# One transformer layer on one core: the second chunk's turns grouped and partly read by ScalarE, four squares ahead of four normalisations, the feed-forward weights turned by DMA

## What was changed

Four things are changed. In the plan, T 3 of chunk 1 comes ahead of the last but one V of chunk 0, one T comes after it, and the last V of chunk 0 moves two steps on, behind scores of chunk 1; units 2 and 4 of chunk 1 are read out by ScalarE, and VectorE's second normalisation of chunk 0 with the preparation of chunk 2 follows that last V. ScalarE normalises blocks 4 and 5 after the squares of blocks 2 and 3 instead of before them. Twelve of TensorE's idle transposes ahead of the attention are gone. The three W are gone: six DMA transposes in the third quarter of the last chunk write the turned weights, and VectorE scales the up half in place at M.

```diff
-WARM = [36, 24, 12]
+WARM = [36, 24]
...
-        if n >= LAG and n - LAG not in (last0 - 1, last0):
+        if n >= LAG and n - LAG != last0 - 1:
...
-            plan += [("V", n - 1), ("V", n)] + [("T", 1, k) for k in left_1]
+            plan += [("T", 1, k) for k in left_1[:-1]] + [("V", n - 1), ("T", 1, left_1[-1])]
...
-        if c == NCH - 1 and n in (first[c] + 53, first[c] + 55, first[c] + 57):
-            plan.append(("W", (n - first[c] - 53) // 2))
...
-        BY_ACT = [("T", 0, UNITS[j]) for j in (1, 3)]
+        BY_ACT = [("T", 0, UNITS[j]) for j in (1, 3)] + [("T", 1, UNITS[j]) for j in (2, 4)]
...
+                    if (c, i) == (NCH - 1, 2):
+
+                        sp.wait_ge(w_quant, NPIECE)
+                        sp.wait_ge(v_ready, NCH)
+                        for m in (2, 3, 0, 1):
+                            cols = slice(F * m, F * (m + 1))
+                            sp.dma_start_transpose(wguT[:, cols].rearrange("p (k t) -> p k t", t=128),
+                                                   wq[:, cols]).then_inc(up_turned if m >= 2 else w_turned, 16)
+                        for dt in range(2):
+                            sp.dma_start_transpose(wpT[:, :, 128 * dt:128 * (dt + 1)],
+                                                   wq[:, F * (4 + dt):F * (5 + dt)]).then_inc(w_turned, 16)
...
-                if pb < 2:
+                if pb == 1:
                     normal_pair()
-                    if pb:
-                        normal_pair()
+                    normal_pair()
...
                             normalise(0, 0)
-                            if c == 1:
-                                normalise(0, 1)
-                                squares(2)
-                                rope_a(2)
-                                rope_b(2)
...
+                        dve.wait_ge(up_turned, 2 * 16)
+                        up = wguT[:, 2 * F:4 * F]
+                        nc.vector.tensor_scalar(up, up, hscale[:, 0:1], None, ALU.mult).then_inc(w_turned_out, 1)
...
-                            if i == RATIO - 1 and 0 < c < NCH - 1:
+                            if i == RATIO - 1 and c < NCH - 1:
                                 normalise(c, 1)
+                            if i == RATIO - 1 and c == 0:
+                                squares(2)
+                                rope_a(2)
+                                rope_b(2)
...
-                keep_warm(WARM[2])
...
-                            pe.wait_ge(turned_out_act, 2)
+                            pe.wait_ge(turned_out_act, 2 * (c + 1))
...
-                pe.wait_ge(w_turned_out, 3)
+                pe.wait_ge(w_turned_out, 1)
+                pe.wait_ge(w_turned, 4 * 16)
...
-                                ins = mm(pp[:, 2 * (n % 2) + half, :], wguT[:, a, F * half + 128 * ht:F * half + 128 * (ht + 1)],
+                                ins = mm(pp[:, 2 * (n % 2) + half, :], wguT[:, 128 * (2 * (F // 128 * half + ht) + a):128 * (2 * (F // 128 * half + ht) + a + 1)],
```

More of the change, by code:

```diff
@@ L141, in layer_kernel @@
         wT = qkv[:, :].bitcast(bf16)
-        wguT = wT[:, 0:2 * 2 * F].rearrange("p (a h) -> p a h", a=2)
+        wguT = wT[:, 0:2 * 2 * F]
         wpT = wT[:, 4 * F:4 * F + (F // 128) * C].rearrange("p (h c) -> p h c", c=C)
@@ L249, in layer_kernel @@
         w_quant = sem("w_quant")
-        w_turned, w_turned_out = sem("w_turned"), sem("w_turned_out")
+        up_turned, w_turned, w_turned_out = sem("up_turned"), sem("w_turned"), sem("w_turned_out")
         rm_scores, rm_done = sem("rm_scores"), sem("rm_done")
@@ L275, in layer_kernel @@
         users = []
-        t_no = o_no = w_no = 0
-        BY_ACT = [("T", 0, UNITS[j]) for j in (1, 3)]
+        t_no = o_no = 0
+        BY_ACT = [("T", 0, UNITS[j]) for j in (1, 3)] + [("T", 1, UNITS[j]) for j in (2, 4)]
         for e in plan:
@@ L295, in layer_kernel @@
                 users.append((e, (maxima_out, 1)))
-            elif e[0] == "W":
-                w_no += 1
-                users.append((e, (w_turned_out, w_no)))
         SLOT = {u: k % 3 for k, (u, _) in enumerate(users)}
@@ L1182, in project_and_attend @@
                 pe.wait_ge(qkv_ready, FIRST_Q)
-                keep_warm(WARM[2])
                 for e in plan:
                     kind = e[0]
-                    if kind in "TOWMQ":
+                    if kind in "TOMQ":
                         if FREED[e]:
```

## The computation

```python
def reference(x, Wq, bq, Wk, bk, Wv, bv, Wo, bo, alpha, w_gate_up, w_proj):   # x: (1, 2048, 256) f32
    xn = (x - mean(x)) / sqrt(var(x) + 1e-5)
    q = (xn @ Wq + bq)            # 16 heads of 16
    k, v = xn @ Wk + bk, xn @ Wv + bv     # 4 groups of 16, each used by 4 heads
    q_hat, k_hat = q / (norm(q) + 1e-6), k / (norm(k) + 1e-6)
    q_r, k_r = rope(q_hat * alpha * 4), rope(k_hat)
    attn = softmax(where(causal, q_r @ k_r.T / 4, -inf))
    a = (attn @ v) @ Wo + bo
    gate, up = split(xn @ ternary(w_gate_up).T)      # w_gate_up: (2048, 256)
    h = silu(gate) * up
    f = rms_norm(h) @ ternary(w_proj).T              # w_proj: (256, 1024)
    return x + a + f
```

## The kernel as it stood

| what | us |
|---|---|
| time of the profiled execution | 419.13 |
| its span | 417.4 |
| TensorE busy | 377.6 (90%) |
| ScalarE busy | 334.2 (80%) |
| VectorE busy | 277.4 (66%) |
| GpSimd busy | 138.5 (33%) |
| exponentials, ScalarE L633, 272 of 1.13 us each (they overlap) | 252.4 busy, 16.6 idle before them |
| ScalarE's read-out of one turned unit, L334 | 1.01 |
| VectorE's read-out of one, L334 | 0.68 |
| DMA transpose, issue to landing | 3.0 (median of 16) |

### Profiler output for the unedited kernel

How to read it: one execution, slowest core, us unless ns; L and a number is a source line. 1 busy time by engine, 2 the same in 40 slices (tenths; PEclk the granted TensorE clock), 3 DMA queues, 4 the chain that set the end, 5 groups by cost and what they waited for, 6 DMA issues and landing times.

```text
span 417.4 us, 7494 instructions
## 1 busy us (share of the span) xinstructions
PE 377.6 (90%) x2866; PEld 151.6 (36%) x2866; DVE 277.4 (66%) x582; ACT 334.2 (80%) x428; POOL 138.5 (33%) x194
## 2 busy tenths in 40 slices
PE   5888877999999998989999899899899799999995
PEld 5566224223222321211222211212133466666664
DVE  5789998996234079994032999995423956666764
ACT  2486895997899889999998999999997466656570
POOL 5830475242220223041400702402003354555450
PEclk9999999999999999999999999999999999999999
DMA  7500011000460001138000102110000000101011
GB/s 171 158 2 0 3 52 52 1 2 0 102 127 26 2 0 39 39 82 147 0 27 2 50 27 75 40 63 2 27 2 25 0 2 2 52 2 51 2 51 55
DMA packets 27947, 16.26 MB, mean 39 GB/s; under 512 B 18561, under 2 KB 25348, under 8 KB 27908
## 3 DMA queue, kind: packets, MB, share of 16 engines
q1 hardware_dynamic: 27456, 15.47, 14.2%
q10 hardware_dynamic: 452, 0.28, 0.2%
HBM read 6.30 MB, written 2.10 MB: 20 GB/s over the span
## 4 chain that ended last, share of the span: by engine, by line
PE 38%; ACT 33%; issue 13%; DVE 9%; POOL 3%; SPq 2%; DMA 1%; ACTq 0%; DVEq 0%
ACT probs L633 32%; PE pp L1302 12%; PE pp L1245 8%; PE pp L1310 6%; PE pp L1224 5%; POOL probs L510 3%; PE pp L1155 3%; PE pp L1095 2%; DMA x<-in_L_attn_x_dram 1%; SPq L383 1%; DVE yden L875 1%; PE pp L1283 1%; PE pp L1265 1%; DVE stacks L1055 1%; PE pp L1123 0%
## 5 line engine op out<-in xcount | busy, mean ns | idle before, releaser
L633 ACT ACTIVATE probs<-pp 128x1024 f32<-128x1024 f32 x272 | 252.4, 1134 | 16.6 <-PE pp L1224 16.5
L1245 PE MATMUL pp<-probs,vst 128*32 128x512 f32 (+3 forms) x1280 | 146.3, 539 | 8.6 <-POOL probs L510 8.5
L510 POOL TENSOR_SCALAR_AFFINE_SELECT probs<-probs 128x256 f32<-128x256 f32 (+1 forms) x112 | 56.5, 522 | 217.3 <-ACT probs L633 215.4
L1224 PE MATMUL pp<-stacks 64*128 64x512 f16 (+3 forms) x640 | 97.7, 351 | 13.9 <-ACT probs L633 4.8
L1224 PEld LDWEIGHTS pp<-stacks 64*128 64x128 f16 x640 | 24.6, 93 | 135.5 <-ACT probs L633 114.1
L539 POOL TENSOR_TENSOR probs<-probs 128x512 f32<-128x512 f32 x27 | 40.9, 1513 | 37.2 <-ACT probs L656 37.2
L1302 PE MATMUL pp<-xh,qkv 128*128 128x512 f16 x128 | 48.5, 379 | 0.0
L1302 PE MATMUL pp<-xl,qkv 128*128 128x512 f16 x128 | 48.5, 379 | 0.0
L1245 PEld LDWEIGHTS pp<-probs,vst 128*32 128x32 f32 x1280 | 27.0, 108 | 54.8 <-issue 37.9
L647 ACT ACTIVATE probs<-pp 128x512 f32<-128x512 f32 x32 | 19.1, 597 | 33.7 <-PE pp L1302 33.5
L1050 DVE TENSOR_TENSOR probs<-probs,pp 128x512 f32<-128x512 f32 x32 | 21.9, 685 | 20.3 <-ACT probs L647 17.4
(11 more groups left out here) (154 smaller groups left out, 372.9 us busy)
## 6 DMA issues: line engine op xcount, KB each, us to landing
x<-in_L_attn_x_dram SPq DMA_DIRECT2D x4, 512.0 KB, 5.1
w<-in_L_ffn_w_gate_up_dram SPq DMA_DIRECT2D x8, 256.0 KB, 2.7
ynum<-yraw SPq DMA_DIRECT2D x16, 128.0 KB, 2.7
yden<-yraw SPq DMA_DIRECT2D x16, 128.0 KB, 2.9
out_dram<-x SPq DMA_DIRECT2D x3, 512.0 KB, 3.0
w<-in_L_ffn_w_proj_dram SPq DMA_DIRECT2D x4, 256.0 KB, 2.7
wqkv<-in_L_attn_Wq_dram SPq DMA_DIRECT2D x1, 256.0 KB, 4.3
wo<-in_L_attn_Wo_dram SPq DMA_DIRECT2D x1, 256.0 KB, 5.4
```

The costliest lines, as they stand in the source:

```text
L510: nc.gpsimd.affine_select(out=d, in_=d, compare_op=ALU.is_ge, fill=0.0, base=0, pattern=[[0, d.shape[1]], [1, BLK]], channel_multiplier=-1 ...
L633: nc.scalar.activation(probs_v[:, n % PRING, 2 * p:2 * p + 2, :], pair(SLOT[("S", n, p)])[:, :, :], ACT.Exp, scale=exp_scale).then_inc(pro ...
L1224: ins = mm(pair(SLOT[u])[:, j, col:col + CH - q0], kst[rows, i, BLK * s:BLK * (s + 1)], qst[rows, c % 2, RATIO // 2 * i + p, q0:CH], start ...
L1245: ins = mm(acc(i)[32 * r:32 * r + 32, q0:CH], vst[:, s, i, :], probs_v[:, n % PRING, bank, col:col + CH - q0], start=s == 0, stop=n == LAS ...
```

## On the chip

Faster: a run takes 0.57% less time than it did.

The kernel after took 418.07 us (median of nine executions, 416.69 to 418.95) against 420.5 us (nine, 418.7 to 421.78): the ratio is 0.9943, 95% interval 0.9923 to 0.9963, so 2.4 us less. The forecast was 417.0 us.

A forecast was written before the change was run, and what follows sets the result against it. VectorE's preparation of chunk 0 was taken to set the pace before the first scores, then ScalarE's idle time in the attention; 420.6 - 2.0 (start) - 0.35 (passage) - 1.2 (weights) = 417.0 us, range 415.3 to 419.0.

The forecast's parts named there:

- the start: Before the first scores: squares first lets VectorE's sum start near 20.2, bringing its read-out of the keys 2.0 us earlier.
- the passage: Chunk 0 to chunk 1: value matmuls leave ScalarE's waiting path, partly offset by its slower last copy; 0.35 us gained.
- just fits the 2.7 us that it idles: At 99 us: VectorE reaches chunk 2's preparation about 2.5 us later, which its 2.7 us of idle time there absorbs.
- The weights: Last chunk: three W leave ScalarE's path, 1.23 us; DMA transposes finish by about 305, needed at 317; counted 1.2 us.
- The clock was expected to stay: TensorE without the idle transposes: its gaps stay near a microsecond, so the clock was expected to stay.
- the idle transposes to be worth nothing: At the start: the idle transposes ran beside VectorE's wait for the squares, so removing them gains nothing.
- The way to the other side: VectorE's later chunk 2 preparation holds chunk 1's accumulators and PSUM slots, DMA transposes land late: 4 us back, about 421; slower 0.04.

The follow-up runs named there:

- preparation first: Against the kernel after, VectorE takes the squares and scaling of chunk 2 ahead of the second normalisation of chunk 0; measured 417.36 us, ratio 0.9934.

## Review

### Why the prediction was right in its direction and too large in two terms

The kernel went from 420.5 to 418.07 us, 2.4 us less (1.6 to 3.2 by the interval), where 3.5 us less (417.0 us) had been forecast. **The main cause of what was gained** is the ScalarE time that two of the three parts free. With the weights turned by DMA and nothing else, the way from the first exponential to the table load behind the last fell from 273.91 to 272.36 us, 1.55 us. With the squares first and nothing else, the first exponential came at 41.49 in place of 43.00 us. **The main cause of what was missing** is that VectorE and GpSimd slow each other where they run side by side: that took 0.8 of the 2.0 us forecast for the start, and gave back the 0.3 us that the passage had won.

- *The start was forecast at 2.0 us and brought 1.3 (1.27 between the two traces, 1.51 with only ScalarE's order changed).* ScalarE was to take the squares of blocks 2 and 3 ahead of other normalisations, so that VectorE's sum of squares need not wait, and all behind it was to come as much earlier. The first half was right: the sum starts at 20.25 in place of 22.32 us, 2.07 us earlier. The step that failed is the assumption that all behind it moves along at its old lengths. The small instructions of the reciprocal root now fall beside GpSimd's eight normalisations (20.2 to 24.5 us). Five of them take 0.45 to 0.53 us each, 2.48 us together in place of 1.12, and a sixth 0.33 in place of 0.24. The kernel before had run into the end of this GpSimd work with a single one, which took 0.82 in place of 0.20 us. The difference, 1.45 - 0.62 = 0.83 us, is what is missing: the way from the sum to the splits of the keys is 13.94 us (20.25 to 34.19), where it was 13.13 (22.32 to 35.45). When GpSimd was held until the root was done, those instructions took 0.20 to 0.24 us again, but GpSimd's eight took 9.10 us in place of 4.32 beside VectorE's wide instructions, TensorE waited for the blocks that they write, and the kernel was slower, 423.2 us. The overlap can be moved; moved to that place it cost more. The Trainium skill ("SBUF — State Buffer", section "Who interferes with whom") says that a VectorE instruction with two SBUF inputs contends with a GpSimd instruction that reads SBUF, and that the one that comes second is blocked until the other is done. By that rule one small VectorE instruction of two inputs would pass for each GpSimd instruction of 4.34 / 8 = 0.54 us; the trace agrees for the three of them that ran beside GpSimd, which start 0.53 to 0.57 us apart. The two ahead of them, integer instructions with one input, were stretched as well (0.45 and 0.50 us), so the number of inputs alone does not sort them.

- *The passage from chunk 0 to chunk 1 was forecast at 0.35 us and brought nothing.* In an execution of the whole change (with twelve idle transposes put back) in which the clock didn't fall, chunk 1's exponentials start 26.51 us behind the first one and not 26.79, so 0.28 us is won, close to the forecast. From there to the exponentials behind the output projection of chunk 0 it is 29.96 us and not 29.65, so 0.31 us is lost again. The step that failed is that VectorE's later preparation of chunk 2 would cost nothing, because it "just fits the 2.7 us that it idles" at 99 us. It looked at VectorE's own slack alone. Counted from the first exponential in that execution, the preparation starts 2.7 us later (2.5 had been forecast) and its rotation ends 3.2 us later: it runs into more of GpSimd's masks, TensorE's wait for a mask grows from 0.84 to 1.20 us and ScalarE's wait from 2.12 to 2.43 us. With the preparation of chunk 2 moved ahead of the second normalisation, into the 3.60 us in which VectorE idled for a transfer, the rotation's parts took 1.70 us in place of up to 2.63, TensorE's wait was 0.33 us and ScalarE's 1.56 us. The same 0.33 and 1.56 us were measured when the passage alone was as in the kernel before, in an execution where a fall of the clock had put most masks behind the rotation.

- *The weights were forecast at 1.2 us and brought 1.55 us at the end of the exponentials.* The three waits of 0.60, 0.29 and 0.34 us are gone, and the 56 last exponentials run in 51.58 us. The four rows that stood there before were busy 51.89 us together: the other 0.3 us is the overlap of neighbouring exponentials that was lost at each of the three waits. The DMA transposes cost no one anything that the trace shows: issue to landing 3.2 to 4.6 us, the last landing near 305.5 us against 317 where they are needed.

- *The clock was expected to stay, and the idle transposes to be worth nothing.* At the start the second holds: with them the first exponential is at 41.67, without them at 41.73 us. The first needs more than one execution. In the profiled one after the change TensorE's granted clock was at half (1.2 of 2.4 GHz) for most of 60 to 64 us, after TensorE had been busy 2.52 of the 4 us before and had just waited 1.24 us for ScalarE; the kernel before had the same wait, 1.23 us, and no fall. Chunk 1's exponentials came 27.99 us behind the first one and not 26.51, so 1.48 us was lost. Such falls are not new with the change: of 29 executions of the kernel before, 21 had a mean granted clock of 0.995 or less, of nine of the kernel after five had 0.994 or less, and with the idle transposes put back nine of 12. At like clocks the median spans are 417.5 us before (six executions at 0.996 to 0.997) and 415.4 after (four at 0.997 to 0.998), 2.1 us apart, and 418.6 (19 at 0.993 to 0.995) and 416.7 (five at 0.993 to 0.994), 1.9 us apart. Two of the 29 executions before had 0.999 and spans of 416.0 and 415.5 us; none after had that.

- *What stays open.* The three parts add up to some 2.8 us by the stages (1.3, 0 and 1.5). Two profiled executions without a fall, of the kernel before and of the whole change with the idle transposes put back, are 2.7 us apart (417.4 and 414.7 us), so in them the parts do add up. The kernel after itself has 1.9 to 2.4 us. In its profiled execution the first scores of chunk 2, at 122.85 us, came after a wait of 0.82 us, and that moved the exponentials 0.41 us. They follow the landing of the last DMA transpose of chunk 2's rows, near 122.6 us. One of the eight transposes had taken 2.71 us of SyncE's queue, where most took 1.3; in the two other kernels without the idle transposes one took 2.28 and 2.47 us, and the latter kernel (preparation first) waited 0.23 us at the same place. In the five kernels that have the idle transposes, the one before among them, none of these eight took over 1.36 us. Why one transpose was held up, and whether the idle transposes bear on it, isn't shown. Nor is whether the weights by DMA make a second fall of the clock in one execution more likely: a mean clock of 0.989 or less, which the one trace that has it (0.989) shows as two falls, came in eight of 42 executions of the kernels with them and in two of 57 of those without. How often each place has a fall wasn't measured either, since each kernel has one trace.

The way to the other side that had been named, a later preparation that holds back chunk 1 by several us through VectorE's read-outs, did not happen: it cost 0.31 us, and through GpSimd.

### What to carry to other kernels

When an edit moves work of VectorE by a few microseconds, look in the trace at what GpSimd does at the new place, in both directions: a chain of small instructions that is cheap alone can take twice as long there (0.50 in place of 0.24 us here), and the masks on GpSimd that someone else waits for grow as well. Slack of an engine is not enough to say that later work is free. Find work that is ready to fill a wait for a transfer instead, as the preparation did here. Where whole times scatter by a microsecond because the clock falls in some executions, compare stages, counted from an event such as the first exponential, and look at the granted clock of each stage before a difference is given to the edit.

### What the runs showed of the hardware that was not expected

- Eight GpSimd normalisations of 128 x 256 took 4.3 us beside small VectorE instructions, five of which took 0.45 to 0.53 us in place of 0.20 to 0.24. Beside wide VectorE instructions the eight took 9.10 us; wide ones of 128 x 1280 took 1.73 to 1.75 us in place of 1.49, and four of 128 x 320 together 2.13 in place of 1.70. In this pair the loss was larger where the VectorE instructions were longer.
- The granted clock of the same program differs from one execution to the next: of 29 executions of the kernel before, the mean was 0.986 to 0.995 in 21 and 0.996 to 0.999 in eight. One fall of about 3.5 us costs 1.48 us where TensorE's turns are what is waited for (60 to 64 us), and 1.54 us among the projections of a later block (70 to 74 us), of which 0.55 us came back at the next wait.
- Six DMA transposes of 128 x 1024 bf16 within 10 us left the exponentials at 0.92 us each (51.58 / 56, and 41.50 / 45 before).
- Of the eight DMA transposes of chunk 2's rows, which take 1.2 to 1.36 us each of SyncE's queue, one took 2.28 to 2.71 us in each of three kernels.
